# The up projection of a quantised GLU layer as a 2x2x2 Strassen product with streamed weight blocks

### What is the reference?

```python
scale = cond @ norm_w.T + 1.0                     # per sequence and feature
ms = jnp.mean(x * x, axis=-1, keepdims=True)
h = x * (scale[:, None, :] * jax.lax.rsqrt(ms + EPS))
u = h @ up_w.T                                    # 512 -> 2 x 2048
val, gate = jnp.split(u, 2, axis=-1)
h = val * jax.nn.gelu(gate, approximate=False)
hq = act_quant(h)                                 # per token, 8 bits
wq = weight_quant(down_w)                         # -1, 0, 1 times a mean
y = hq @ wq.T                                     # 2048 -> 512
return y + x
```

### What was edited?

The up projection of a pair of hidden tiles (a "unit", 256 gate and 256 value features) is taken as a 2 x 2 block product. The blocks of the activation are (two halves of the tokens) x (two halves of the 512 features), those of the weights are (two halves of the features) x (value, gate). Seven products of the Winograd form of Strassen's scheme take the place of eight. Each product is still 12 matmuls of f16 parts, now of 256 columns. Products that share a result are summed in PSUM; ACT copies three intermediate sums to SBUF and DVE adds three times per unit. POOL makes the four sums of activation blocks (S1 to S4) for every group, and the four sums of weight blocks (T1 to T4) once.

Seven weight blocks of a unit are larger than the four of before: two stay in SBUF, five are written to a DRAM scratch in the first group and from then on are read back for each unit of each group, 1,280 KB at a time, into a window of two slots. x is read twice, once for the operands and once for the residual. The 64 tokens of a half sequence are stored apart. The maximum over the partitions that set the power-of-two scale was a reduction on POOL; it is now a transpose and a small matmul on PE. The weights' scaling moves to ACT (value) and POOL (gate).

The loop over groups takes two per turn, with all units written out. Core of the diff (units, products, the two vector engines in a steady group, the stream):

```diff
-            def up_half(j, half, ps, parity):
-                n_mm = 3 * KD
-                c = 0
-                for k in range(KD):
-                    for w_part, h_part in ((0, 0), (0, 1), (1, 0)):
-                        rhs = hT[:, bass.ds(parity * 2 * HP + h_part * HP + k * NT, NT)]
-                        last = pe.matmul(ps, weight(j, half, k, w_part), rhs, start=(c == 0), stop=(c == n_mm - 1))
-                        c += 1
-                return last
+            def product(ps, u, b, par, fresh):
+                for jj in range(2):
+                    for k in range(2):
+                        for w_part, a_part in ((0, 0), (0, 1), (1, 0)):
+                            first = jj == 0 and k == 0 and w_part == 0 and a_part == 0
+                            last = pe.matmul(ps[:, jj * TH:(jj + 1) * TH], wtile(u, b, w_part, jj, k),
+                                             hT[:, par, b, a_part, k, :], start=fresh and first,
+                                             stop=jj == 1 and k == 1 and w_part == 1, skip_group_check=True)
+                return last
...
+            def unit(g, u, par, more, preparing=False, special=False):
+                n = g * NU + u
+                ps = f_ps[u % 2]
...
+                product(ps, u, A11, par, True).then_inc(p1_ready, 1)
...
+                product(v_ps, u, A12, par, True).then_inc(p2_ready, 1)
...
+                    pe.wait_ge(ws_loaded[u % 2], 16 * (4 * g - 4 + u // 2 + 1))
+                pe.wait_ge(p1_copied, n + 1)
+                product(ps, u, S2, par, False).then_inc(p6_ready, 1)
...
+                product(g_ps, u, S3, par, True).then_inc(p7_ready, 1)
...
+                pe.wait_ge(u2_copied, n + 1)
+                product(ps, u, S1, par, False).then_inc(p5_ready, 1)
...
+                pe.wait_ge(p7_copied, n + 1)
+                product(g_ps, u, A22, par, False).then_inc(p4_ready, 1)
...
+                pe.wait_ge(gate2_ready, n + 1)
+                product(ps, u, S4, par, False).then_inc(p3_ready, 1)
...
+            def copy_p1(n, u):
...
+                act.copy(ta[:, u % 2, :], f_ps[u % 2]).then_inc(p1_copied, 1)
+            def copy_u2(n, u):
...
+                act.copy(tb[:, :], f_ps[u % 2]).then_inc(u2_copied, 1)
...
+            def copy_p7(g, u):
...
+                act.copy(tc, g_ps).then_inc(p7_copied, 1)
...
+            def value1(n, u):
...
+                dve.tensor_tensor(t, v_ps, t, ALU.add).then_inc(val1_ready, 1)
+            def gate2(n, u):
...
+                dve.tensor_tensor(tc, f_ps[u % 2], tc, ALU.add).then_inc(gate2_ready, 1)
+            def value2(n, u):
...
+                dve.tensor_tensor(tb[:, :], g_ps, tb[:, :], ALU.add).then_inc(val2_ready, 1)
...
+            def make_t(c):
...
+                pool.tensor_tensor(wsource(c, T3), wsource(c, G2), wsource(c, T1),
+                                   ALU.subtract).then_inc(t_made, 1)
...
+                pool.tensor_tensor(wsource(c, T1), wsource(c, T1), wsource(c, V1),
+                                   ALU.subtract).then_inc(t_made, 1)
...
+            def sums(g, p):
...
+                pool.tensor_tensor(s3b[:, :, :], a1[:, 0:2, :], a2[:, 0:2, :], ALU.subtract).then_inc(s_ready, 1)
...
+            def load_weights(n, u):
+                sp.wait_ge(p3_ready, n)
+                sp.dma_start(wslot((u + 1) % 2), ws_dram[(u + 1) % NU]).then_inc(ws_loaded[(u + 1) % 2], 16)
...
-            pool.wait_ge(smax_ready, 1)
-            pool.partition_all_reduce(smax_all[:, :], smax[:, :], P, ABSMAX).then_inc(smax_reduced, 1)
...
+            turn(stat_ps[0:1, 0:P], smax[:, :], ident[:, :]).then_inc(smaxT_ready, 1)
```

More of the change, by code:

```diff
@@ L243, in store_group, with load_rows @@
-            def store_group(g, slot, first):
-                for i in range(TG):
-                    sp.wait_ge(y_ready, first + i + 1)
-                    sp.dma_start(out[g * TG + i], x_tile(slot, i)).then_inc(stored, 16)
+                    sp.dma_start(stage[:, c % 2, :, half, :], upw_c[half, c]).then_inc(stage_loaded[c % 2], 16)
+            def load_rows(dst, g, p, loaded):
+                for b in range(2):
+                    sp.dma_start(dst[b * HT:(b + 1) * HT, :, :],
+                                 x_v[g * TG + 2 * p + b]).then_inc(loaded, 16)
@@ L270, in _ @@
[L270 to L280, removed]
+            load_rows(xres[:, 0, :, :], 0, 0, x0_loaded[0])
@@ new lines, in _, with units @@
+            sp.wait_ge(xT_ready, TG + 4)
+            load_rows(xin[:, :, :], 2, 0, xin_loaded)
+            sp.wait_ge(ws_stored[0], 8 * NU)
+            sp.wait_ge(ws_stored[1], 8 * NU)
+            load_weights(NU - 1, NU - 1)
+            def units(g, more):
+                n = g * NU
+                for u in range(NU):
+                    if more or u < NU - 1:
+                        load_weights(n + u, u)
+                    if u == 1:
+                        sp.wait_ge(stored, 128 * g - 128)
+                        load_residual(g - 1)
+                    if u == 2 and more:
+                        sp.wait_ge(xT_ready, TG * g + TG + 2)
+                        load_rows(xin[:, :, :], g + 1, 1, xin_loaded)
@@ new lines, in _, with group @@
+            sp.wait_ge(xT_ready, 2 * TG + 4)
+            load_rows(xin[:, :, :], 3, 0, xin_loaded)
+            store_group(0)
+            def group(g):
+                units(g, True)
+                sp.wait_ge(xT_ready, TG * g + TG + 4)
+                load_rows(xin[:, :, :], g + 2, 0, xin_loaded)
+                store_group(g - 1)
+            with sp.Fori(0, 6) as r:
+                group(2 * r + 2)
+                group(2 * r + 3)
+            units(G - 2, True)
+            store_group(G - 3)
@@ new lines, in _ @@
+            rms(0, 0)
+            rms(1, 2)
+            scale_gate(0)
+            make_t(0)
+            scale_gate(1)
+            make_t(1)
+            rms(2, 0)
+            for c in range(NU):
+                if c + 2 < NU:
+                    scale_gate(c + 2)
+                    make_t(c + 2)
+                if c == 2:
+                    sums(1, 0)
+                    low(1, 0, 1)
+                if c == 4:
+                    rms(3, 2)
+                if c == 7:
+                    sums(1, 1)
+                    low(1, 1, 1)
@@ L342, in _, with prepare @@
+            def prepare(g, par):
+                rms(2 * g, 0)
+                sums(g, 0)
+                low(g, 0, par)
+                rms(2 * g + 1, 2)
+                sums(g, 1)
+                low(g, 1, par)
+            prepare(2, 0)
+            with pool.Fori(0, 6) as r:
+                prepare(2 * r + 3, 1)
+                prepare(2 * r + 4, 0)
+            prepare(G - 1, 1)
         @block.scalar
         def _(act):
-            def square(m, slot, i, g):
-                act.wait_ge(x_loaded, 16 * g + 16)
-                if not isinstance(m, int) or m > 0:
-                    act.wait_ge(xT_ready, m)
-                act.activation(xn[:, :], x_tile(slot, i), ACT.Square, accum_out=ssq[:, :]).then_inc(ssq_ready, 1)
@@ L463, in _, with square @@
-            add_magic(3)
-            act.wait_ge(down_ready, TG * (G - 1))
-            take_magic(1)
-            take_magic(3)
-            for j in range(5, NF, 2):
-                add_magic(j)
-                take_magic(j)
+            def square(tile, at, src):
+                if not isinstance(tile, int) or tile >= 4:
+                    act.wait_ge(rstd_ready, tile - 2)
+                if not isinstance(tile, int) or tile > 0:
+                    act.wait_ge(ssq_ready, tile)
+                act.activation(junk[:, :], src, ACT.Square, accum_out=ssq[:, at:at + 1]).then_inc(ssq_ready, 1)
@@ new lines, in max_taken, with magnitude @@
+            def max_taken(g, u):
+                if u > 1:
+                    act.wait_ge(maxstep, 7 * g + u - 1)
+                if u == 0 and (not isinstance(g, int) or g > 0):
+                    act.wait_ge(maxstep, 7 * g)
+            def magnitude(g, u):
+                n = g * NU + u
+                act.wait_ge(h1_ready, n + 1)
+                act.wait_ge(h2_ready, n + 1)
+                src = h_pair(u).rearrange("p (j s n) -> p s j n", j=2, s=2)
+                if u == 0:
+                    if not isinstance(g, int) or g > 0:
+                        act.wait_ge(maxT_ready, g)
+                    act.activation(runmax2[:, :, :, :], src, ACT.Abs).then_inc(abs_ready, 1)
+                else:
+                    dst = tcd[:, :, :].rearrange("p s (j n) -> p s j n", j=2)
+                    act.activation(dst, src, ACT.Abs).then_inc(abs_ready, 1)
@@ new lines, in _ @@
+            for p in range(2):
+                act.wait_ge(x0_loaded[p], 32)
+                for half in range(2):
+                    square(2 * p + half, 2 * p + half, xres[:, p, half, :])
+            for p in range(2):
+                act.wait_ge(rstd_ready, 2 * p + 2)
+                for half in range(2):
```

(247 more changed lines are left out.)

1118 lines of the change are left out of this document (590 added, 528 removed).

### What did one profiled run look like?

One profiled execution on the slowest core, in us unless ns is written; L12 is line 12 of the kernel. 1 busy time (PEld: TensorE's weight loads), 2 busy tenths in 40 slices (PEclk: granted clock), 3 DMA queues, 4 the chain that ended last, 5 costly groups with the idle time before them and its releaser, 6 DMA issues.

```text
span 1640.6 us, 27642 instructions
## 1 busy us (share of the span) xinstructions
PE 1611.8 (98%) x7728; PEld 768.1 (47%) x7759; DVE 848.1 (52%) x1476; ACT 441.6 (27%) x772; POOL 114.0 (7%) x230
## 2 busy tenths in 40 slices
PE   4999999999999999999999999999999999999998
PEld 3555444444444444444444444444444444444444
DVE  4886545545454454545545455454544545454445
ACT  4642213222132222213213122231222223122123
POOL 3340000000000000000000000000000000000000
PEclk9999999999999999999999999999999999999999
DMA  6211010010100001010010100101000010000001
GB/s 238 78 64 39 0 52 0 10 41 0 51 0 19 32 0 51 0 50 1 0 51 0 51 0 13 38 0 51 0 26 26 0 51 0 26 0 6 20 0 52
DMA packets 23216, 46.65 MB, mean 28 GB/s; under 512 B 1632, under 2 KB 2208, under 8 KB 22688
## 3 DMA queue, kind: packets, MB, share of 16 engines
q1 hardware_dynamic: 23200, 46.44, 7.9%
HBM read 29.66 MB, written 16.78 MB: 28 GB/s over the span
## 4 chain that ended last, share of the span: by engine, by line
PE 92%; issue 4%; POOL 2%; DMA 0%; ACT 0%; DVE 0%; SPq 0%; POOLq 0%; DVEq 0%
PE banks L761 77%; PE banks L790 13%; PE banks L724 3%; POOL xbuf L310 2%; DMA xbuf<-in_x_dram 0%; POOL hT L332 0%; ACT h L383 0%; POOL rstd L301 0%; ACT h L380 0%; POOL msq L297 0%; DVE xbuf L571 0%; ACT xbuf L387 0%; DVE wT L503 0%; POOL first_rms L322 0%; POOL msq L299 0%
## 5 line engine op out<-in xcount | busy, mean ns | idle before, releaser
L761 PE MATMUL banks<-hT,wT 128*128 (+1 forms) x6144 | 1341.2, 379 | 2.1 <-DVE wT L503 2.1
L761 PEld LDWEIGHTS banks<-hT,wT 128*128 (+1 forms) x6144 | 600.8, 98 | 709.4 <-DVE hT L518 2.3
L527 DVE SCALAR_TENSOR_TENSOR h<-banks,unscale,glu 128x512 f32 (+1 forms) x256 | 192.1, 750 | 562.2 <-PE banks L761 548.5
L360 ACT ACTIVATE glu<-banks,unscale 128x512 f32<-128x512 f32 x256 | 175.8, 687 | 1001.0 <-PE banks L761 998.6
L790 PE MATMUL banks<-tern_q 128*128 128x512 bf16 x993 | 224.6, 379 | 2.3 <-DVE tern_q L545 0.5
L366 ACT ACTIVATE glu<-h 128x512 f32 (+1 forms) x256 | 159.4, 623 | 126.2 <-DVE h L527 126.2
L536 DVE TENSOR_TENSOR runmax<-glu,runmax 128x512 f32<-128x512 f32 x256 | 177.8, 695 | 12.4 <-ACT glu L366 12.1
L541 DVE TENSOR_TENSOR h<-h,banks 128x512 f32 (+1 forms) x256 | 172.8, 678 | 6.0 <-issue 6.0
L790 PEld LDWEIGHTS banks<-tern_q 128*128 128x128 bf16 x1024 | 100.0, 98 | 115.2 <-DVE tern_q L545 1.0
L545 DVE TENSOR_SCALAR tern_q<-h (+1 forms) x248 | 105.3, 425 | 27.4 <-PE banks L790 0.8
L297 POOL TENSOR_TENSOR msq<-ssq,rms_consts 128x1 f32<-128x1 f32 x60 | 27.6, 460 | 1304.0 <-ACT xn L349 1304.0
(11 more groups left out here) (74 smaller groups left out, 267.7 us busy)
## 6 DMA issues: line engine op xcount, KB each, us to landing
xbuf<-in_x_dram SPq DMA_DIRECT2D x16, 1024.0 KB, 5.3
out_dram<-xbuf SPq DMA_DIRECT2D x64, 256.0 KB, 2.0
xbuf<-in_L_cond_up_w_dram SPq DMA_DIRECT2D x16, 512.0 KB, 4.3
tern_q<-in_L_cond_down_w_dram SPq DMA_DIRECT2D x4, 1024.0 KB, 13.1
h<-in_L_cond_norm_w_dram SPq DMA_DIRECT2D x1, 256.0 KB, 2.8
h<-in_cond_dram SPq DMA_DIRECT2D x1, 32.0 KB, 2.6
```

The lines of the kernel that those rows point to most:

```text
L360: act.activation(glu[:, b, :], gate_ps[b], ACT.Gelu, scale=unscale[:, bass.ds(j, 1), 1]).then_inc(gelu_ready, 1)
L527: dve.scalar_tensor_tensor(out=tile_of(h, j), in0=val_ps[b], scalar=unscale[:, bass.ds(j, 1), 0], in1=glu[:, b, :], op0=ALU.mult, op1=ALU. ...
L761: last = pe.matmul(ps, weight(j, half, k, w_part), rhs, start=(c == 0), stop=(c == n_mm - 1))
```

### What were the times without the change?

| what | value |
|---|---|
| time, median of 3 runs | 1643.08 us (1642.62 to 1643.14) |
| span of the profiled execution | 1640.6 us |
| PE busy | 1611.8 us (98%), 7728 instructions |
| weight loads (PEld) | 768.1 us (47%) |
| DVE busy | 848.1 us (52%) |
| ACT busy | 441.6 us (27%) |
| POOL busy | 114.0 us (7%) |
| granted TensorE clock | 1.000 over the whole span |
| DMA | 46.65 MB, mean 28 GB/s |
| idle of PE before its first transposes of x | 15.5 us |

### What was expected?

PE was taken to bound the kernel, busy for 98% of the span. The terms summed as 1643 - 167 + 20 + 13 + 30 + 10 - 4 = 1545 us, lowered to 1535 us, range 1495 to 1590.

### Did it help?

The kernel now needs 5.7% less time.

| | before | after |
|---|---|---|
| time, median | 1643.11 us (1642.62 to 1643.49) | 1548.99 us (1547.88 to 1549.97) |
| ratio | | 0.9428, 95% interval 0.9414 to 0.9441 |
| span of the profiled execution | 1640.6 us | 1547.1 us (its time: 1548.88 us) |

The account below looks back on a forecast made before the run.

Parts of the forecast that it names:

- The products: Up projection: 10752 matmuls of 256 columns at 109 ns replace 6144 of 512 at 218 ns, 167 us less.
- The weight load hidden: Up projection: weight loads stay hidden behind 256-column matmuls, with perhaps 2 ns more each, 20 us.
- Stalls in the later groups: Up projection: bank copies and adds fit behind one product, except when ACT does other work; 2 us a group, 30 us.
- The preparation in the first group: First group: 96 more weight transposes, 13 us; copies and subtractions by ACT and DVE beside the GLU, 10 us.
- The stream: Weight blocks read back: 1.25 MB has about 11.8 us to land, so it stays off the path.
- The start: Kernel start: the 10.6 us POOL gap behind the reduction goes, a chain of block sums on POOL comes; 4 us less.
- The rival: Up projection: weight loads not hidden, 125 ns or more a matmul, about 1706 us; chance of slower 0.07.
- the small terms: The small amounts in the forecast's sum, taken as rather too high, so 1545 us was lowered to 1535 us.

### Why was the prediction right in the whole and wrong in two terms?

The prediction gave 1535 us, with a range of 1495 to 1590; 1549 us was measured. The main cause of the measured gain is the one it named: TensorE sets the time, one of eight products is gone, and a matmul of 256 columns takes half as long as one of 512. This is shown, not only argued. With the eighth product put back into the changed kernel it took 1710.8 us, 162 us more, for 168 us of matmuls. With the matmuls of the kernel before cut into two of 256 columns it took 1657.5 us, only 14.9 us more. With eight products the new arrangement is 68 us slower than the kernel before; that is what it costs beside the product that it saves.

- **The products (right, a little too small).** It took 167 us off and gave 20 us back for narrower matmuls, 147 us in all. Measured start to start, a matmul took 216.2 ns before and 109.2 ns after, so 16 groups save 16 x 9.7 = 155 us. The 218 ns it began from was a busy time divided by a count, which holds the modelled ends. The Trainium skill ("TensorE: Matmul & The Clock Gate", section "Back-to-back issue gap") gives N/2.4 + 2.5 ns as the gap of an isolated matmul at the full clock, from which an estimate is 215.8 ns for 512 and 109.2 ns for 256 columns. The traces agree with both, in streams with a weight load for each matmul. For such a stream the same section gives 131 ns at 512 columns; the traces show 216.2 ns.
- **The weight load hidden (right).** It was read from transposes of 128 columns that followed one another every 77 ns, which is a busy time as well; from start to start they take 55 ns (eight from 131.67 to 132.11 us in the kernel before). In the later groups PE loads weights for 74.7 of 89.8 us and is idle for 0.11 us.
- **Stalls in the later groups, 30 us (wrong, far too large).** This is one of the two steps that failed. It supposed that ACT and DVE would sometimes be late with a copy or an add. The 14 later groups fell by 132.2 us where their matmuls fell by 135.5 us, so all that came back there is 3.3 us. One product of 1.3 us was enough cover for a copy of 0.58 us or an add of 0.69 us with the hops between engines, and for the other work of ACT that was feared in between. PE was idle for 0.1 us a group.
- **The preparation in the first group, 10 + 13 us (wrong, far too small).** This is the other step that failed: it took 13 us for more weight transposes and 10 us for copies and subtractions of ACT and DVE beside the GLU, as if only the surplus of engine time counted, and counted no waits. The first group's up projection grew by 40 us although its products shrank by 9.7 us; 50 us came in, against 23. PE alone would need about 96 us (73.4 us of products and 212 transposes at 0.11 us); it took 140.9. Of the 44 us between, PE was idle for 29.8 (before: 0.7), and for 14.6 us it was busy beyond that price, most of it at half clock (0.93 granted over the stage, 1.00 before; the modelled ends of the work ahead of each wait are in it too). The largest wait, 18.3 us in all, is for the next weight block, scaled by ACT. DVE takes the block's maxima for 2.4 us only after it has split the last part of the block before, then ACT scales it in 1.15 us, so that some 4.0 us pass before there are transposes again, and PE has one product of 1.3 us to cover them. After five of the seven such waits the product behind ran partly or wholly at half clock. Without the maxima the kernel took 1533.5 us, 15.5 us less: the maxima within this chain are shown as a part of the loss. With the maxima only moved to the start of the unit it took 1553.2 us, since DVE then waited 18.1 us for the block's transfer. What the rest of the loss would come down to with a better order, the runs do not show.
- **The stream (right).** It said that 1.25 MB would land within 11.8 us; the median was 5.7 us. With a fifth of the stream the kernel took 1547.8 us, the same.
- **The start (right in direction).** The gap behind the reduction on POOL went, as it said, and block sums came in, though for the first group it is DVE and not POOL that makes the four sums of activation blocks (0.7 us each, in between its splits of weights). PE waited 3.0, 1.1 and 3.0 us for those splits, and the first product began 1.2 us earlier instead of 4 us. The second began only at 37.45 us, after another wait for a scaled block (3.7 us).
- **Not foreseen.** The end is 3.6 us longer: the last results leave in eight transfers, issued in 5.0 us, where there were four, issued in 2.3 us. The second group gained 4.0 us instead of 9.7, since 64 transposes of the down weights lie in it now (24 before) and PE waits in it, 1.4 us for a sum of DVE and 0.8 us for copies of ACT.

The two wrong terms lie on opposite sides and nearly cancel: 27 us too much for the later groups, 27 us too little for the first. That the total came so near is luck, not a proof of its parts. The terms add up to 1545 us; the 4 us up to the measured 1549 are the end (3.6 us), the second group (5.7) and the start (2.8), less the 8 us by which the products did better. The other 10 us are what the prediction took off because it held the small terms for too high. The rival, a weight load that shows behind 256 columns (125 ns a matmul, 1706 us), did not come; no row shows the 27 ns that it adds to the 98 ns of a load.

### What carries over to other kernels?

Where TensorE is busy through, as in the later groups here, a product less was worth nearly its full weight, because everything that comes in (copies, adds, a stream of weights) had one product's length or more to hide behind; price it from start to start, not from busy time. Look for what comes back in the stage that runs once: there the same extra work stands in a chain from engine to engine, in the order of each engine's instructions, and it must be costed as a chain of latencies, not as surplus load. Moving a link early only exchanges one wait for another when the link before it is a transfer that can't start earlier.

### What did the runs show of the hardware that was not expected?

A DVE operation on 128x2 elements took 1.89 us in all eight units, as long as the POOL operation (128x1024, 1.89 us) that had begun at the same time; its neighbours took 0.17 us, and with POOL started after it, it took 0.23 us. In the same stretch the running maximum (128x1024, both inputs in SBUF) took 2.10 us beside POOL's work. It took 1.23 us in the later groups, and at most 1.25 us anywhere in the kernel with the maxima moved to the start of the unit. There it mostly ran beside no operation of POOL; where it began just ahead of one (104.47 and 104.56 us), POOL's took 1.65 us instead of 0.67. The Trainium skill ("SBUF — State Buffer", section "Who interferes with whom") says that these two engines share one pair of ports under an exclusive lock; the 1.89 us agree with that.

PE's clock fell to half (0.50 granted) after some waits and not after others of the same length. Of the seven waits for a scaled block in the first group, five were followed by a product that took 2.1 to 2.8 us instead of 1.47 (waits of 2.2 to 3.7 us; ahead of the first of them PE was at half clock already), two by one of 1.47 us (2.51 and 2.48 us). The wait of 2.18 us ahead of the second group was followed by a product of 1.47 us in the changed kernel and by one of 2.72 us in the kernel without the maxima. In that kernel the six waits of about 0.55 us for a scaled block had no slower product behind them. What decides is not shown.
